# A second bank pair for the row-maxima jobs of an attention cycle

### Which function is being tuned?

```python
# x: (1, 2048, 256); context: (1, 1601, 192); 16 heads of 64; one null key in front
q = layer_norm(layernorm(x)) @ Wq
k, v = split(context @ Wkv)
k, v = concat(null_k, k), concat(null_v, v)          # 1602 keys
sim = einsum('bhid,bhjd->bhij', q * sqrt_scale, k * sqrt_scale)
attn = softmax(sim, axis=-1)
out = layer_norm(einsum('bhij,bhjd->bhid', attn, v) @ Wout)
x = x + out
x = x + ffn(layernorm(x))                            # 256 -> 1024 -> 1024 -> 256, weights of +1 and -1
```

### What was edited?

The two banks of ps_o and the two of ps_x become one tensor of four banks, in the order ps_o 0, ps_x 0, ps_x 1, ps_o 1. In a cycle marked "third" the post job writes the idle ps_o bank and the ps_x bank beside it. The pre job's maxima are then taken by two VectorE instructions, one per head, first the bank that the post job will overwrite; the post job waits for that one only, and for the idle ps_o bank to be free. A spare job of such a cycle waits until the post job's maxima are taken. Marked are 17 of the 26 cycles in each of the first seven pairs, and 13 in the last: 132 in all.

```diff
@@ -82,6 +82,13 @@
             if x < len(stream):
                 plan[c][where].append((x, stream[x]))
                 x += 1
+    blocked = (7, 20) if last else (7, 20) + tuple(c + 1 for c in K_AT + Q_AT)
+    third = 0
+    for c in range(CYCLES):
+        plan[c]["third"] = None
+        if c not in blocked and plan[c]["post"] and plan[c]["pre"][0][1][2] < MXJ - 1:
+            plan[c]["third"] = third
+            third += 1
     y = 0
     for c in range(CYCLES):
         jobs = []
@@ -100,13 +107,13 @@
             assert x >= len(stream)
             plan[c]["C"].append((x, C_AT.index(c)))
             x += 1
-    return plan, x, y
-
-
-PLAN_FIRST, X_FIRST, Y_FIRST = plan_pair(True, False)
-PLAN, X_PAIR, Y_PAIR = plan_pair(False, False)
-PLAN_LAST, X_LAST, Y_LAST = plan_pair(False, True)
-assert X_FIRST == X_PAIR
+    return plan, x, y, third
+
+
+PLAN_FIRST, X_FIRST, Y_FIRST, THIRD_FIRST = plan_pair(True, False)
+PLAN, X_PAIR, Y_PAIR, THIRD_PAIR = plan_pair(False, False)
+PLAN_LAST, X_LAST, Y_LAST, _ = plan_pair(False, True)
+assert X_FIRST == X_PAIR and THIRD_FIRST == THIRD_PAIR
 
 
 def plan_head():
@@ -147,6 +154,11 @@
 
     ended = sum(c > (KT * (qb + 1) - 1) // 2 + 1 for qb in range(QB - 1))
     return 1 - ended % 2, ended
+
+
+def third_bank(c):
+
+    return spare_bank(c)[0] if c else 0
 
 
 def y_before(plan, step):
@@ -351,8 +363,10 @@
 
 
         ps_s = [psum(f"ps_s{r}", [P, 2, 512]) for r in range(S_BUFS)]
-        ps_o = [psum(f"ps_o{r}", [P, 512]) for r in range(2)]
-        ps_x = psum("ps_x", [P, 2, 512])
+        ps_ox = psum("ps_ox", [P, 4, 512])
+        ps_o = [ps_ox[:, 3 * r, :] for r in range(2)]
+        ps_x = ps_ox[:, 1:3, :]
+        ps_m = [ps_ox[:, 2 * r:2 * r + 2, :] for r in range(2)]
         ps_tr = ps_c = [ps_s[0][:, g, :] for g in range(2)]
         ps_v = [ps_s[1][:, g, :] for g in range(2)]
         ps_t = ps_o
@@ -376,7 +390,7 @@
         vh_made, vh_free = sem("vh_made"), sem("vh_free")
         v_stored = [sem(f"v_stored{r}") for r in range(2)]
         ln_stats, ln_var, ln_sd, ln_rs, ln_out = sem("ln_stats"), sem("ln_var"), sem("ln_sd"), sem("ln_rs"), sem("ln_out")
-        x_made, x_free = sem("x_made"), sem("x_free")
+        x_made, x_free, x_half_free = sem("x_made"), sem("x_free"), sem("x_half_free")
         y_job_made, y_job_free = sem("y_job_made"), sem("y_job_free")
         w_loaded = [sem(f"w_loaded{u}") for u in range(2)]
         v_loaded = [sem(f"v_loaded{u}") for u in range(2)]
@@ -425,6 +439,10 @@
             if pair is None:
                 return j
             return X_PAIR * pair[0] + HEAD_X + j
+
+        def post_bank(c, plan):
+
+            return ps_x if plan[c]["third"] is None else ps_m[third_bank(c)]
 
         def head_x(j):
 
@@ -1068,14 +1086,18 @@
                 dve.wait_ge(q_lo, QB * nxt + c + 1)
                 dve.sem_inc(y_job_free, 1)
 
-            def maxima(j, job, pair, ps):
+            def maxima(j, job, pair, ps, halves=None):
 
                 dn, qb, i = job
                 at = x_count(j, pair)
                 if i == 0 and pair is not None or qb:
                     dve.wait_ge(mx_made, blocks(0 if pair is None else pair[0] + dn, qb))
                 dve.wait_ge(x_made, at + 1)
-                if i < MXJ - 1:
+                if halves is not None:
+                    g, h = halves
+                    dve.reduce_max(mxh[:, g, i // MXF, i % MXF:i % MXF + 1], ps[:, g, 0:MXW], AX.X).then_inc(x_half_free, 1)
+                    dve.reduce_max(mxh[:, h, i // MXF, i % MXF:i % MXF + 1], ps[:, h, 0:MXW], AX.X).then_inc(x_free, 1)
+                elif i < MXJ - 1:
                     dve.reduce_max(mxh[:, :, i // MXF, i % MXF], ps[:, :, 0:MXW], AX.X).then_inc(x_free, 1)
                 else:
                     dve.reduce_max(mxh[:, :, :, MXF], ps[:, :, 0:4 * MXR].rearrange("p g (t k) -> p g t k", k=MXR), AX.X).then_inc(x_free, 1)
@@ -1185,14 +1207,14 @@
                     seed(0, 0)
                 for c in range(CYCLES):
                     for j, job in plan[c]["pre"]:
-                        maxima(j, job, pair, ps_x)
+                        maxima(j, job, pair, ps_x, None if plan[c]["third"] is None else (third_bank(c), 1 - third_bank(c)))
                     for j, job in plan[c - 1]["spare"] if c else []:
                         if job[0] == "K":
                             rest_of_keys(job[2], j, pair)
                         elif job[0] == "Q":
                             rest_of_queries(job[2], j, pair)
                     for j, job in plan[c]["post"]:
-                        maxima(j, job, pair, ps_x)
+                        maxima(j, job, pair, post_bank(c, plan))
                     if c < CYCLES - 1:
                         seed(n, c + 1)
                     elif not last:
@@ -1368,7 +1390,7 @@
                                          start=(k == 0), stop=(k == PAIRS - 1))
                 last.then_inc(x_made, 1)
 
-            def spare(c, j, job, pair):
+            def spare(c, j, job, pair, plan=None):
 
                 at = y_count(j, pair)
                 ps = y_bank(c, j, pair)
@@ -1382,6 +1404,8 @@
                         pe.wait_ge(y_job_free, at - 1)
                 else:
                     pe.wait_ge(y_job_free, at)
+                    if plan[c]["third"] is not None:
+                        pe.wait_ge(x_free, x_count(plan[c]["post"][-1][0] + 1, pair))
                     ended = spare_bank(c)[1]
                     if not (is_first(pair) and ended <= 0):
                         pe.wait_ge(o_copied, QB * pair[0] + ended)
@@ -1527,8 +1551,17 @@
                     scores(n, u, 2 * c)
                     scores(n, u, 2 * c + 1)
                     for j, job in plan[c]["post"]:
-                        pe.wait_ge(x_free, x_count(j, pair))
-                        maxima(j, job, pair, ps_x)
+                        if plan[c]["third"] is None:
+                            pe.wait_ge(x_free, x_count(j, pair))
+                        else:
+                            pe.wait_ge(x_half_free, THIRD_PAIR * n + plan[c]["third"] + 1)
+                            pe.wait_ge(y_job_free, y_count(y_before(plan, 2 * c - 2), pair))
+                            if c == 0:
+                                if not first:
+                                    pe.wait_ge(o_copied, QB * n - 1)
+                            elif not (first and spare_bank(c)[1] <= 0):
+                                pe.wait_ge(o_copied, QB * n + spare_bank(c)[1])
+                        maxima(j, job, pair, post_bank(c, plan))
                     for j, i in plan[c]["C"]:
                         attn_out_0(i, j)
                     if c:
@@ -1540,7 +1573,7 @@
                         for s in (STEPS - 2, STEPS - 1):
                             values(n - 1, 1 - u, s, plan, pair)
                     for j, job in plan[c]["spare"]:
-                        spare(c, j, job, pair)
+                        spare(c, j, job, pair, plan)
                 if last:
                     turn_block_0()
                     for s in (STEPS - 2, STEPS - 1):
```

### What does the profiler show before the change?

One profiled execution on the slowest core, in us unless ns is written; L12 is line 12 of the kernel. 1 busy time (PEld: TensorE's weight loads), 2 busy tenths in 40 slices (PEclk: granted clock), 3 DMA queues, 4 the chain that ended last, 5 costly groups with the idle time before them and its releaser, 6 DMA issues.

```text
span 1347.2 us, 20221 instructions
## 1 busy us (share of the span) xinstructions
PE 1307.7 (97%) x7316; PEld 683.9 (51%) x7316; DVE 820.0 (61%) x1084; ACT 916.3 (68%) x1176; POOL 956.3 (71%) x480
## 2 busy tenths in 40 slices
PE   7989999999999999999999999999999979999998
PEld 3334444444444444444444444444444638787876
DVE  5456666666666666676666666666676485454432
ACT  3348878777878787787788778878888653324142
POOL 0008999999999999999999999999999741010100
PEclk9999999999999999999999999999999989999999
DMA  5241112011201121012112111201331220210000
GB/s 161 71 142 49 33 32 65 33 33 33 81 32 37 31 70 33 32 40 66 32 33 65 32 33 33 88 25 41 112 105 45 86 75 9 94 57 22 1 16 16
DMA packets 59733, 70.56 MB, mean 52 GB/s; under 512 B 14321, under 2 KB 42036, under 8 KB 59636
## 3 DMA queue, kind: packets, MB, share of 16 engines
q1 hardware_dynamic: 53780, 64.17, 15.2%
q10 hardware_dynamic: 5856, 5.11, 1.2%
HBM read 51.57 MB, written 17.69 MB: 51 GB/s over the span
## 4 chain that ended last, share of the span: by engine, by line
PE 91%; ACT 3%; DVE 3%; issue 2%; DMA 0%; SPq 0%; ACTq 0%; DVEq 0%
PE ps_o L1493 27%; PE ps_s L1480 21%; PE ps_x L1350 12%; PE ps_x L1587 7%; PE ps_s L1587 4%; PE ps_o L1408 4%; PE ps_s L1559 3%; PE ps_s L1335 2%; PE ps_o L1397 2%; PE ps_o L1399 2%; PE ps_s L1337 2%; PE ps_o L1430 1%; PE ps_x L1355 1%; PE ps_x L1367 1%; ACT prob L910 1%
## 5 line engine op out<-in xcount | busy, mean ns | idle before, releaser
L692 POOL TENSOR_TENSOR acc<-acc,prob 128x1024 f32<-128x1024 f32 x343 | 817.1, 2382 | 60.6 <-ACT prob L910 11.5
L1079 DVE TENSOR_REDUCE mxh<-ps_x 128x2 f32<-128x1024 f32 x374 | 458.5, 1226 | 301.2 <-PE ps_x L1350 297.0
L910 ACT ACTIVATE prob<-ps_s,keybias 128x1024 f32<-128x1024 f32 x416 | 441.3, 1111 | 131.3 <-PE ps_s L1480 128.6
L1493 PE MATMUL ps_o<-prob,vp 128*64 128x512 f32 x1664 | 403.9, 606 | 0.0
L890 ACT ACTIVATE ps_s<-shift 128x512 f32<-128x512 f32 (+1 forms) x400 | 309.3, 814 | 0.0
L1350 PE MATMUL ps_x<-kh,qh 64*128 64x512 f32 x748 | 185.1, 491 | 2.8 <-DVE mxh L1079 1.4
L1493 PEld LDWEIGHTS ps_o<-prob,vp 128*64 128x64 f32 x1664 | 101.1, 136 | 170.6 <-issue 160.7
L1480 PE MATMUL ps_s<-qh,kh 64*128 64x512 f32 x832 | 169.4, 402 | 7.5 <-DVE ps_s L1180 5.7
L1350 PEld LDWEIGHTS ps_x<-kh,qh 64*128 64x128 f32 x748 | 69.7, 183 | 197.2 <-DVE mxh L1079 122.3
L1180 DVE COPY ps_s<-shift 128x512 f32<-128x512 f32 (+1 forms) x216 | 155.7, 724 | 16.7 <-ACT prob L910 16.6
L1480 PE MATMUL ps_s<-ql,kh 64*128 64x512 f32 x832 | 165.1, 391 | 0.0
(11 more groups left out here) (161 smaller groups left out, 1176.2 us busy)
## 6 DMA issues: line engine op xcount, KB each, us to landing
shift<-m_scratch SPq DMA_DIRECT2D x32, 512.0 KB, 3.7
rb<-r_scratch SPq DMA_DIRECT2D x64, 128.0 KB, 3.0
o_scratch<-o_sb SPq DMA_DIRECT2D x32, 256.0 KB, 2.1
otb<-o_scratch SPq DMA_DIRECT2D x4, 2048.0 KB, 8.3
v_scratch<-vsb SPq DMA_DIRECT2D x13, 512.0 KB, 3.2
vp<-v_scratch SPq DMA_DIRECT2D x8, 832.0 KB, 5.1
xs<-in_x SPq DMA_DIRECT2D x4, 512.0 KB, 6.6
xres<-in_x ACTq DMA_DIRECT2D x1, 2048.0 KB, 10.2
```

The costliest lines, as they stand in the source:

```text
L692: gp.tensor_tensor(a, so_far, term, ALU.add).then_inc(sums_p, 1)
L910: act.activation(prob[:, slot(u, s), :, :], ps_s[s % S_BUFS][:, :, :], ACT.Exp, bias=keybias[:, kt:kt + 1], scale=SCALE).then_inc(p_made, 1)
L1079: dve.reduce_max(mxh[:, :, i // MXF, i % MXF], ps[:, :, 0:MXW], AX.X).then_inc(x_free, 1)
L1493: last = pe.matmul(ps_o[qb % 2][rows(g), :], vp[u][:, kt, rows(g)], prob[:, slot(u, s), g, :], start=(kt == 0), stop=(kt == KT - 1))
```

### How fast was the old version?

| what | value |
|---|---|
| median time | 1351.09 us |
| profiled execution's own time | 1349.0 us |
| its span | 1347.2 us |
| PE busy | 1307.7 us (97%) |
| POOL busy | 956.3 us (71%) |
| ACT busy | 916.3 us (68%) |
| DVE busy | 820.0 us (61%) |
| POOL adds into acc (L692) | 343 of 2382 ns and 32 of 2394 ns |
| DVE maxima of two banks (L1079) | 374 of 1226 ns |
| granted PE clock, mean | 0.996 |

### What was expected?

The prediction took TensorE and GpSimd to share the attention's pace, with GpSimd taking back most of TensorE's 36 us. Only GpSimd's idle time was subtracted: 1351.1 - 5.4 = 1345.7 us, range 1341 to 1350.5 us.

### Faster or slower?

Change in run time: -0.32%.

| | before | after |
|---|---|---|
| median time | 1350.97 us (6 runs) | 1346.57 us (6 runs, 1345.78 to 1348.35) |
| ratio of the times, 95% interval | | 0.9968 (0.9958 to 0.9978) |
| span of the profiled execution | 1347.2 us | 1344.1 us |

The change makes the kernel 0.32% faster, 4.4 us. From the page of the kernel after: the span, the chain that ended last by engine, and the groups of POOL's adds, of the maxima of two banks, of the post job's matmuls, and of the two reductions that now replace one.

What follows compares the result with a forecast made beforehand.

Steps and rivals of the forecast that it cites:

- Two engines share the pace, and GpSimd has no room: In the attention, TensorE and GpSimd set the pace; GpSimd's eleven adds take 27.6 us without a gap, blocks 31.34 us apart.
- most of TensorE's gain would be lost: In the attention, most of TensorE's 36 us was to come back as waiting for GpSimd, whose work is unchanged.
- 0.27 us a cycle for TensorE, 36 us: In 132 marked cycles the post job no longer waits for the pre job's reduction: up to 0.27 us each, 36 us.
- The split reduction costs VectorE 0.15 us a cycle and it has room: In marked cycles VectorE pays for two reductions in place of one, some 0.15 us a cycle, and has room.
- The ring of eight tiles fills and the exponentials wait: In the attention TensorE runs ahead, the ring of eight tiles fills, and the exponentials wait for GpSimd: most of 36 us.
- What remains is GpSimd's own idle time, about 5 us, and one or two at the end: The net gain: GpSimd's idle time of about 5 us, nearly all in the first pairs, plus one or two us at the end.
- The output projection of block 0 can't move much: In the last pair, block 0's output projection hangs on GpSimd's normalisation, so it can't move much further; no size given.
- The way to the other side: In the attention, a new engine order, seeding delayed about 0.1 us in 132 cycles, or later GpSimd blocks: about 1355 us; slower 0.08.

### Why was the prediction right, and the step of it that failed?

**The main cause.** The change gives TensorE about 27 us, and GpSimd takes back all but 4.4 us of it. With GpSimd's adds made light (only the first head is added from a block's third tile on, so that about half the work is left), the kernel takes 1351.15 us before the change and 1324.54 us after it: 26.6 us. With full adds it takes 1350.97 and 1346.57 us. GpSimd's adds stand 31.3 us a block apart before and after, 125.3 us a pair of heads, or 125.5 us with a gap of 0.43 us that most pairs have; TensorE could go at 122.2 us a pair after the change, and is held to 125.1 us on average.

**Two engines share the pace, and GpSimd has no room: right.** The prediction read this from eleven adds in 27.6 us without a gap. It is easily missed: on the page GpSimd is busy 71% of the span, and inside the attention 94.4 to 94.9 us of every 100, because the profile counts an add as 2.38 us where the next one starts about 2.5 us after it. The Trainium skill, "Perfetto Trace Analysis", section "GPSIMD Engine Instruction", advises to time this engine by the spacing of starts and not by the reported duration; by that rule 27.6 / 11 = 2.51 us is its true price. The trace agrees: a block's 12 adds at 2.51 us and one normalisation, 1.2 us from its start to the next add's, come to 31.3 us, which is the distance of the blocks.

**GpSimd was at the brink before, but not yet the limit: half seen.** The prediction said that most of TensorE's gain would be lost. The kernel before with light adds took 1351.15 us, no less than with full ones, with a pair in 125.75 us; so the change moved the limit from TensorE's cycle to GpSimd. That was only 0.2 to 0.4 us a pair away: 125.5 us as its adds went after the change, 125.3 us without the gap.

**0.27 us a cycle for TensorE, 36 us: too large.** The wait of the second maxima job did go: from the last score to the values it is 0.54 us after 0.83 us. But the whole gain is 26.6 us, 0.20 us a cycle. Over one pair the 17 changed cycles gained between nothing and 0.29 us each. Of two neighbouring ones one became 0.27 us shorter and one 0.18 us; in the second ScalarE's seeding of the scores ended only 0.15 us before they started, which may be the reason, but was not tested. As the term was lost behind GpSimd in any case, the error didn't reach the sum.

**The split reduction costs VectorE 0.15 us a cycle and it has room: right.** It is 692 + 681 ns in place of 1226 ns, and the weight loads of the full maxima jobs, which waited 120.3 us for it before, waited 75.7 us after.

**The ring of eight tiles fills and the exponentials wait: this step failed.** They waited 0.6 us in all for GpSimd. TensorE itself waited, at the sums job, which needs a block's last add: 12.2 us in six waits, five of them for the last block of a pair, the first at 476 us, when its lead had grown long enough. With the sums job of that block one cycle later, its wait for GpSimd fell to 1.1 us, the exponentials' rose to 6.7 us, TensorE's waits for ScalarE at the sums jobs rose from 6.1 to 14.1 us, and the kernel took 1348.0 us. Which wait holds the lead matters little, since GpSimd's pace is behind both. The prediction had reasoned from the larger buffer and not from the dependence with the least slack.

**What remains is GpSimd's own idle time, about 5 us, and one or two at the end: right in size, by other parts.** The prediction counted on all 5.4 us of GpSimd's waits, and its sum left out the one or two at the end that it had named. GpSimd waited for exponentials 5.4 us before and 2.5 us after, so 2.9 us of that were won and not all. From its first add to the start of the last pair's block 2 it took 940.33 us before (99.48 to 1039.81) and 937.16 us after (99.74 to 1036.90), which is 3.2 us less and nearly the 3.1 us by which the profiled spans differ. The medians differ by 4.4 us; no trace shows where the rest lies. That the forecast of 1345.7 us came within 0.9 us of the 1346.57 measured is therefore in part luck.

**The output projection of block 0 can't move much: right, and it cost more than thought.** TensorE came to it early, waited 5.4 us for the data that GpSimd's normalisation, a store and a load bring, and then ran its 32 matmuls in 8.94 us where they had taken 7.17 us. It started 3.9 us earlier than before and ended 2.1 us earlier. With the normalisation of that block put behind the eighth add of the following block and not behind its last, the wait was gone and the kernel took 1343.9 us, though TensorE then waited 2.13 us at the sums job just ahead and had a granted clock of 0.61 over 4.4 us that began 1.1 us after it.

**The way to the other side didn't come.** No stall made GpSimd's blocks later; its pace is the same to 0.02 us in a block.

### What carries over to other kernels?

Before you shorten the busiest engine's cycle, take the spacing of starts on every other engine in that stage and ask how much shorter the cycle can get until the next one binds: here 125.75 us a pair against 125.3 to 125.5 us. A gain of 27 us was worth 4.4 us, and with half of GpSimd's adding left out 22 us more came free. To find out whether an engine is the hidden limit, make its work light and run the kernel both before and after the change. Where a lead builds up, the tightest dependence holds it (the consumer of a finished sum), not the deepest buffer.

### What did the runs show of the hardware?

A short wait of TensorE can cost twice, in the wait and in the clock behind it. The stretches of the changed kernel before, in and after the wait of 1.75 us at 476 us (busy time of each engine, then the granted clock):

```profile
470.00:474.00 4.00, 4.00 (x32) 2.17 (x30) 2.57 (x5) 3.41 (x5) 3.71 (x3) 1.00 0.00 0
474.00:476.20 2.20, 0.50 (x4) 0.00 (x0) 0.57 (x1) 1.31 (x2) 2.11 (x1) 1.00 0.00 0
...
477.40:481.80 4.40, 4.40 (x22) 2.24 (x19) 3.01 (x4) 3.33 (x4) 4.40 (x3) 0.61 0.32 83
481.80:486.00 4.20, 4.20 (x30) 2.16 (x26) 2.66 (x5) 2.85 (x5) 3.91 (x3) 1.00 0.53 183
...
728.20:732.60 4.40, 4.40 (x24) 2.57 (x25) 2.63 (x4) 2.77 (x4) 4.40 (x3) 0.77 0.29 78
```

The granted clock was 1.00, and 0.61 over the 4.4 us that began 1.2 us after the wait: most of that stretch at the lower of its two levels, 1.2 GHz and not 2.4. By these numbers it cost 4.4 x 0.39 = 1.7 us, as much as the wait. It was 0.77 behind the wait of 3.30 us at 727 us (last row) and 0.61 behind that of 2.74 us at 978 us, but 1.00 behind those of 1.44 us at 601 us, 1.95 us at 852 us and 1.02 us at 1035 us. A wait of 1.95 us left the clock alone where one of 1.75 us did not, so the length of the wait alone does not tell. At the output projection, behind a wait of 5.4 us, it was 0.80 over the 8.9 us, where before the change it was 1.00. The Trainium skill, "TensorE: Matmul & The Clock Gate", section "What's actually happening", says that the clock gate is set "based on how busy the PE has been recently"; the drop behind four of these seven waits fits that. What the slow clock cost the whole kernel no run measured apart; where GpSimd set the pace anyway, it should have been hidden.

GpSimd's adds have one gap that keeps its own rhythm: 0.43 to 0.49 us, behind every 64 instructions that the trace shows on it in the attention (it ends at 149.59, 304.19, 458.58, 612.95, 767.29 and 921.63 us, some 154.4 us apart). The kernel before has it too. What makes it is not shown.
